# Half of up for the next expert held in a second buffer and copied under a mask; softmax's reciprocal moved to ScalarE

## What was changed

Two things are changed. In the routed part the loads of chunks 6 and 7 are gone. A second buffer `wn` of 128 x 8192 bf16 takes the second half of up of the next expert with one indirect DMA, issued in block b after its other loads and after the copy for block b; it moves data where b is the first block of its expert. Ahead of each block VectorE copies `wn` into chunks 6 and 7 of `w` with eight `copy_predicated` of 1024 columns, under a mask that is set where the block is the first of its expert: two copies ahead of each of its two evictions of down, four behind them. TensorE waits for the copies (`v_cp`) at the second half of up. The rows of `wn` and the mask are worked out with the routing. In attention ScalarE makes one over the row sums as exp(-ln(sum)) in two buffers, two pairs behind a unit's last pair, in place of VectorE's `reciprocal`. The rest of the diff renames semaphores.

```diff
@@ -23,7 +23,7 @@
 NTL = NB
 NTHR = -(-T // BLK)
 ROWS_A = NE * 6 * 128
-ROWS_B = NE * 6 * 128
+ROWS_B = NE * 4 * 128
 SKIP = 65536.0
 PAD = 8192
 SCALE = float(1.0 / np.sqrt(128.0))
@@ -31,6 +31,7 @@
 NEG = -1e30
 I32 = mybir.dt.int32
 U32 = mybir.dt.uint32
+MASK = mybir.dt.uint16
 
 
 def prep_shared(ins):
@@ -72,10 +73,9 @@
 
     g, u = half(ins["L0_ffn_rg"]), half(ins["L0_ffn_rw1"])
     s["rwa"] = np.concatenate([g[:, 0], u[:, 0], g[:, 1]], axis=1).reshape(ROWS_A, 4096)
-    s["rw"] = np.concatenate(
-        [u[:, 1], ins["L0_ffn_rw2"].reshape(NE, 8, 128, 4, 512).transpose(0, 3, 2, 1, 4
-                                                                          ).reshape(NE, 4, 128, 4096)],
-        axis=1).reshape(ROWS_B, 4096)
+    s["rwu"] = u[:, 1].transpose(0, 2, 1, 3).reshape(NE * 128, 8192)
+    s["rw"] = ins["L0_ffn_rw2"].reshape(NE, 8, 128, 4, 512).transpose(0, 3, 2, 1, 4
+                                                                      ).reshape(ROWS_B, 4096)
     s["sw"] = chunks(ins["L0_ffn_sg"], ins["L0_ffn_sw1"], ins["L0_ffn_sw2"], NSH)
 
     s["sw2"] = np.ascontiguousarray(
@@ -126,6 +126,7 @@
     ("wa", [128, 16, 16], F32),
     ("rwa", [ROWS_A, 4096], F32),
     ("rw", [ROWS_B, 4096], F32),
+    ("rwu", [NE * 128, 8192], F32),
     ("sw", [NSH * 24 * 128, 2048], F32),
     ("sw2", [512, 8192], F32),
     ("rb", [NE, 2048], F32),
@@ -212,7 +213,7 @@
         self.ropet = at("ropet", R + 33 * K + 512, 512, BF16)
         self.wo_sb = at("wo_sb", Q, 4 * 8192, BF16)
         self.PT = at("PT", R, 4 * 1024, BF16)
-        self.rl = at("rl", R + 8 * K, 512, F32)
+        self.rl = at("rl", R + 8 * K, 2 * 512, F32)
         self.bo = at("s_bo", R + 38 * K + 512, D, BF16, 1)
         self.x3 = at("x_t3", P + 64 * K, 2 * D, F32)
         self.ao = at("ao", P + 80 * K, 2 * D, F32)
@@ -248,7 +249,7 @@
         Z = C + 8 * K
         self.xg = at("xg", Z, D, BF16)
         self.gt = at("gt", Z + 12 * K, 2 * 512, BF16)
-        self.widx = at("widx", Z + 14 * K, NB * 6, U32)
+        self.widx = at("widx", Z + 14 * K, NB * 10, U32)
         E = Z + 17 * K
         W = E + 12 * K + 256
         self.tmp = at("dtmp", W, 12 * 256, F32)
@@ -260,9 +261,12 @@
         self.tb32 = at("tb32", E, 2048, F32, 96)
         self.w = at("w", W, 24 * 2048, BF16)
         self.xT = at("xT", L, 2 * DT * BLK, BF16)
-        self.hb = at("hb", L + 16 * K, 1024, BF16)
-        self.hbT = at("hbT", L + 18 * K, 1024, BF16)
-        self.ys = at("ys", L + 24 * K, 2 * D, F32)
+        self.hb = at("hb", L + 8 * K, 1024, BF16)
+        self.hbT = at("hbT", L + 10 * K, 1024, BF16)
+        self.wn = at("wn", L + 12 * K, 8192, BF16)
+        self.pidx = at("pidx", Z + 4 * K, NB + 1, U32)
+        self.first = at("first", Z + 4 * K + 512, NB, MASK)
+        self.ys = at("ys", L + 32 * K, 2 * D, F32)
         self.ds = at("ds", W, 4 * 8192, BF16)
         self.hT = [at("hT0", L + 48 * K, 8192, BF16), at("hT1", W + 64 * K, 8192, BF16)]
         self.yg = at("yg", L, 2 * 2 * D, F32)
@@ -590,18 +594,36 @@
                 e.wait_ge(s.p_av, p - 3)
             e.activation(self.PT[:, (p % 4) * 1024:(p % 4 + 1) * 1024], self.sps[p % 2],
                          AF.Exp, scale=SCALE).then_inc(s.a_ex, 1)
+            for u in range(len(self.UNITS)):
+                if self.last_pair(u) + self.LAG == p:
+                    self.scalar_inverse(e, u)
+        for u in range(len(self.UNITS)):
+            if self.last_pair(u) + self.LAG >= self.NPAIR:
+                self.scalar_inverse(e, u)
+
+    def last_pair(self, u):
+        return (self.ENDS[u] + 1) // 2 - 1
+
+    def scalar_inverse(self, e, u):
+
+        s = self.s
+        rl = self.rl[:, (u % 2) * 512:(u % 2 + 1) * 512]
+        e.wait_ge(s.p_av, self.last_pair(u) + 1)
+        if u >= 2:
+            e.wait_ge(s.v_yn, u - 1)
+        e.activation(rl, self.lp[u % 2], AF.Ln).then_inc(s.a_rl, 1)
+        e.wait_ge(s.a_rl, 2 * u + 1)
+        e.activation(rl, rl, AF.Exp, scale=-1.0).then_inc(s.a_rl, 1)
 
     def vector_att(self, e):
         s = self.s
         for u, (qi, kv) in enumerate(self.UNITS):
             e.wait_ge(s.p_av, (self.ENDS[u] + 1) // 2)
-            if u >= 1:
-                e.wait_ge(s.v_yn, u)
-            e.reciprocal(self.rl, self.lp[u % 2]).then_inc(s.v_rl, 1)
-            e.wait_ge(s.v_rl, u + 1)
+            e.wait_ge(s.a_rl, 2 * u + 2)
             e.tensor_tensor(self.group(qi, kv),
                             self.avp[u % 2].rearrange("p (h t) -> p h t", h=4),
-                            self.rl.rearrange("p (h t) -> p h t", h=4),
+                            self.rl[:, (u % 2) * 512:(u % 2 + 1) * 512].rearrange(
+                                "p (h t) -> p h t", h=4),
                             ALU.mult).then_inc(s.v_yn, 1)
 
 
@@ -948,20 +970,43 @@
         e.wait_ge(s.v_dp, 27)
         e.tensor_scalar(eb, eb, float(NE - 1), None, ALU.min).then_inc(s.v_dp, 1)
         e.wait_ge(s.v_dp, 28)
-        same, row = a[:, 64:64 + NB], a[:, 128:128 + NB]
+        same, row, rowd = a[:, 64:64 + NB], a[:, 128:128 + NB], a[:, 192:192 + NB]
         e.wait_ge(s.x1_out0, 128)
         e.wait_ge(s.x1_out1, 128)
-        e.tensor_tensor(same[:, 1:NB], eb[:, 1:NB], eb[:, 0:NB - 1], ALU.is_equal
-                        ).then_inc(s.v_dp, 1)
+        e.memset(same[:, 0:1], 0.0)
+        e.tensor_tensor(same[:, 1:NB], eb[:, 1:NB], eb[:, 0:NB - 1], ALU.is_equal)
+        e.tensor_scalar(rowd, eb, 512.0, None, ALU.mult).then_inc(s.v_dp, 1)
         e.tensor_scalar(row, eb, 768.0, None, ALU.mult).then_inc(s.v_dp, 1)
         e.wait_ge(s.v_dp, 30)
-        e.scalar_tensor_tensor(row[:, 1:NB], same[:, 1:NB], SKIP, row[:, 1:NB],
-                               ALU.mult, ALU.add).then_inc(s.v_dp, 1)
+        e.scalar_tensor_tensor(rowd, same, SKIP, rowd, ALU.mult, ALU.add)
+        e.scalar_tensor_tensor(row, same, SKIP, row, ALU.mult, ALU.add).then_inc(s.v_dp, 1)
         e.wait_ge(s.v_dp, 31)
-        e.tensor_tensor(self.widx.rearrange("p (j c) -> p j c", c=6),
-                        row.unsqueeze(2).broadcast_to([128, NB, 6]),
+        w3 = self.widx.rearrange("p (j c) -> p j c", c=10)
+        e.tensor_tensor(w3[:, :, 6:10], rowd.unsqueeze(2).broadcast_to([128, NB, 4]),
+                        self.ccol[:, 0:4].unsqueeze(1).broadcast_to([128, NB, 4]), ALU.add)
+        e.tensor_tensor(w3[:, :, 0:6], row.unsqueeze(2).broadcast_to([128, NB, 6]),
                         self.ccol.unsqueeze(1).broadcast_to([128, NB, 6]), ALU.add
                         ).then_inc(s.v_wi, 1)
+        ends = end.unsqueeze(1).broadcast_to([128, NB, 16])
+        e.wait_ge(s.v_wi, 1)
+        e.scalar_tensor_tensor(c3, c3, 1024.0, ends, ALU.mult, ALU.add).then_inc(s.v_wi, 1)
+        e.wait_ge(s.v_wi, 2)
+        e.tensor_reduce(rowd, c3, AXX, ALU.min).then_inc(s.v_wi, 1)
+        e.wait_ge(s.v_wi, 3)
+        e.tensor_tensor(c3, rowd.unsqueeze(2).broadcast_to([128, NB, 16]), ends, ALU.is_ge
+                        ).then_inc(s.v_wi, 1)
+        e.wait_ge(s.v_wi, 4)
+        e.reduce_sum(row, c3, AXX).then_inc(s.v_wi, 1)
+        e.wait_ge(s.v_wi, 5)
+        e.tensor_scalar(row, row, 128.0, None, ALU.mult).then_inc(s.v_wi, 1)
+        e.wait_ge(s.v_wi, 6)
+        e.scalar_tensor_tensor(row, same, SKIP, row, ALU.mult, ALU.add)
+        e.tensor_scalar(rowd, eb, 128.0, None, ALU.mult).then_inc(s.v_wi, 1)
+        e.wait_ge(s.v_wi, 7)
+        e.tensor_tensor(self.pidx[:, 0:1], rowd[:, 0:1], self.ccol[:, 0:1], ALU.add)
+        e.tensor_tensor(self.pidx[:, 1:NB + 1], row, self.ccol[:, 0:1].broadcast_to([128, NB]),
+                        ALU.add)
+        e.tensor_scalar(self.first, same, 0.0, None, ALU.is_equal).then_inc(s.v_wi, 1)
 
     def vector_rows(self, e):
 
@@ -1147,12 +1192,16 @@
         last_a = e.to_reg(ROWS_A - 1)
         last_t = e.to_reg(T - 1)
         last_y = e.to_reg(2 * T - 1)
+        last_p = e.to_reg(NE * 128 - 1)
+        last_d = e.to_reg(ROWS_B - 1)
         self.gpsimd_rows(e, 0, last_t)
         e.wait_ge(s.cv_out, 16 * 96)
         for b in range(NB):
             for c in range(12):
                 if c == 8 and b + 1 < NB:
                     self.gpsimd_rows(e, b + 1, last_t)
+                if c in (6, 7):
+                    continue
                 if b >= 1 and c < 8:
                     e.wait_ge(s.p_gu, 4 * (b - 1) + c // 2 + 1)
                 elif b >= 1:
@@ -1161,12 +1210,15 @@
                     e.wait_ge(s.v_sg, 64)
                     e.wait_ge(s.h_out0, 128)
                     e.wait_ge(s.h_out1, 128)
+                    e.wait_ge(s.v_wi, 8)
+                    self.gpsimd_next(e, 0, last_p)
+                k = c if c < 6 else c - 2
                 e.indirect_dma_start(
                     out=self.w[:, c * 4096:(c + 1) * 4096], out_offset=None,
                     in_=self.rwb if c < 6 else io["rw"],
                     in_offset=bass.IndirectOffsetOnAxis(
```

(42 more changed lines are left out.)

## What the kernel has to compute

```
x = x + layernorm(attention(layernorm(x)))   # [8, 2048, 2048], 16 query heads, 4 key/value heads, causal, rotary
x = x + layernorm(ffn(layernorm(x)))
def ffn(x):                                  # 16 routed experts, 2 shared; D = 2048, F = 1024
    aff = sigmoid(x @ wa);  topk_p, topk_i = top_k(aff, 2);  topk_p /= sum(topk_p)
    expert(x) = (gelu(x @ g + gb) * (x @ w1 + b1)) @ w2 + b2
    routed = sum over the token's two experts of topk_p * expert(x)
    return x + shared(x) + routed
```

## Where the time went without the edit

| what | value |
|---|---|
| time, median of 3 runs | 3425.07 us (3413.57 to 3454.18) |
| the profiled execution | 3426.64 us, span of its slowest core 3425.1 us |
| TensorE matmul busy | 2916.0 us (85%) |
| VectorE busy | 1122.2 us (33%) |
| ScalarE busy | 695.0 us (20%) |
| GpSimd busy | 852.3 us (25%) |
| chain that ended last | PE 52%, DMA 29%, DVE 9%, issue 5% |

### Profiler output for the unedited kernel

One profiled execution on the slowest core, in us unless ns is written; L12 is line 12 of the kernel. 1 busy time (PEld: TensorE's weight loads), 2 busy tenths in 40 slices (PEclk: granted clock), 3 DMA queues, 4 the chain that ended last, 5 costly groups with the idle time before them and its releaser, 6 DMA issues.

```text
span 3425.1 us, 38494 instructions; the slowest of 8 cores (3388.5 to 3425.1 us)
## 1 busy us (share of the span) xinstructions
PE 2916.0 (85%) x13830; PEld 1307.9 (38%) x14086; DVE 1122.2 (33%) x1677; ACT 695.0 (20%) x882; POOL 852.3 (25%) x891
## 2 busy tenths in 40 slices
PE   6999978899989998989888978878885799779884
PEld 3444433344334443434334433333332344333331
DVE  6444455665445420211111111111110121114566
ACT  4222355675333300001000000000000000001111
POOL 0000100000000004001445534444442355431222
PEclk9999999999999999999999989889997899999997
DMA  8488799999556665978846597883799827788785
GB/s 231 73 111 114 114 134 108 110 110 115 146 163 167 168 130 77 131 141 190 230 110 194 147 203 202 203 194 78 190 242 220 196 61 165 152 197 281 280 294 197
DMA packets 140455, 562.57 MB, mean 164 GB/s; under 512 B 68572, under 2 KB 77020, under 8 KB 92224
## 3 DMA queue, kind: packets, MB, share of 16 engines
q0 software_dynamic: 110048, 400.67, 62.7%
q1 hardware_dynamic: 30224, 159.42, 13.5%
HBM read 1316.49 MB, written 208.71 MB: 445 GB/s over the span
## 4 chain that ended last, share of the span: by engine, by line
PE 52%; DMA 29%; DVE 9%; issue 5%; POOL 3%; ACT 2%; another core or an unknown queue 1%; SPq 0%; DVEq 0%; POOLq 0%; ACTq 0%
DMA w<-rw,widx 16%; PE f_ps L1244 12%; PE f_ps L1075 9%; PE qkv_ps L459 8%; PE f_ps L1259 6%; PE av_ps L580 3%; PE l_ps L578 3%; DMA yg<-y_scratch 3%; PE s_ps L566 3%; PE f_ps L642 3%; DMA x_scratch<-ao 3%; DMA w<-rwb_scratch,widx 3%; DVE rl L600 2%; DMA h_scratch<-hst 2%; DMA x_t<-x 1%
## 5 line engine op out<-in xcount | busy, mean ns | idle before, releaser
L1244 PE MATMUL f_ps<-w,xT 128*128 128x512 bf16 x2960 | 695.3, 388 | 60.3 <-DMA w<-rw,widx 36.7
L1259 PE MATMUL f_ps<-w,hbT 128*128 128x512 bf16 x1457 | 398.8, 435 | 200.2 <-DMA w<-rw,widx 170.7
L1075 PE MATMUL f_ps<-qT,ring 128*128 128x512 bf16 x2005 | 448.1, 383 | 30.7 <-DVE hst L1110 17.4
L1244 PEld LDWEIGHTS f_ps<-w,xT 128*128 128x128 bf16 x3008 | 296.6, 99 | 439.1 <-issue 103.7
L1164 POOL DMA_INDIRECT w<-rw,widx x282 | 279.4, 991 | 517.3 <-PE f_ps L1259 373.1
L1164 POOL DMA_INDIRECT w<-rwb_scratch,widx x282 | 281.2, 997 | 281.3 <-PE f_ps L1244 205.0
L1259 PEld LDWEIGHTS f_ps<-w,hbT 128*128 128x128 bf16 x1504 | 153.8, 106 | 425.7 <-issue 300.4
L591 ACT ACTIVATE PT<-s_ps 128x1024 bf16<-128x1024 f32 x272 | 278.5, 1024 | 162.4 <-PE s_ps L566 162.4
L1075 PEld LDWEIGHTS f_ps<-qT,ring 128*128 128x128 bf16 x2048 | 201.5, 99 | 275.4 <-issue 40.0
L1292 DVE TENSOR_TENSOR hb<-f_ps,gt 128x512 bf16<-128x512 f32 x94 | 65.0, 692 | 720.0 <-PE f_ps L1244 414.4
L459 PE MATMUL qkv_ps<-ln1T,wslot 128*128 128x512 bf16 x1255 | 275.1, 379 | 2.3 <-ACT vsb L384 0.9
(11 more groups left out here) (179 smaller groups left out, 2260.4 us busy)
## 6 DMA issues: line engine op xcount, KB each, us to landing
rwb_scratch<-rwa POOLq DMA_DIRECT2D x96, 1024.0 KB, 33.1
x_t<-x SPq DMA_DIRECT2D x32, 1024.0 KB, 10.4
yg<-y_scratch SPq DMA_DIRECT2D x16, 2048.0 KB, 13.4
ring<-sw POOLq DMA_DIRECT2D x32, 512.0 KB, 20.1
x_scratch<-ao SPq DMA_DIRECT2D x16, 1024.0 KB, 10.6
xe<-x_scratch SPq DMA_DIRECT2D x16, 1024.0 KB, 9.4
out<-o SPq DMA_DIRECT2D x16, 1024.0 KB, 4.8
wslot<-wq POOLq DMA_DIRECT2D x16, 512.0 KB, 7.7
```

What stands on the lines that cost most here:

```text
L1075: m = e.matmul(self.fps[2 + G % 4], w[:, i * 128:(i + 1) * 128], self.ln2T[:, i * T + tc * 512:i * T + (tc + 1) * 512], start=(i == 0), st ...
L1244: m = e.matmul(self.fps[q], self.xT[:, x0 + i * BLK:x0 + (i + 1) * BLK], self.w[:, q * 8192 + i * 512:q * 8192 + (i + 1) * 512], start=Fal ...
L1259: m = e.matmul(self.fps[4 + dc % 2], self.hbT[:, fg * 128:(fg + 1) * 128], self.w[:, (8 + dc) * 4096 + fg * 512: (8 + dc) * 4096 + (fg + 1 ...
```

## Timing with the edit

Change in run time: +4.4%.

The changed kernel is slower: the ratio to the kernel before is 1.0435, 95% interval 1.0364 to 1.0506. The median of its four runs is 3631.51 us against 3419.86 us, and the profiled execution took 3559.45 us, with a span of 3557.9 us on its slowest core. In some executions one half of the chip (cores 0 to 3 or 4 to 7) is granted a lower clock and takes some per cent longer; a ratio leaves those executions out, here two of the four, and where none is left no ratio is given.

The account below looks back on a forecast made before the run. The prediction took the load of an expert's weights, with saturated DMA engines, to bound the routed part. It summed 3425 + 45 (changes of expert) - 28 (attention) to about 3442 us and predicted 3444 us, range 3405 to 3490.

Parts of the forecast that it names:

- The half loaded ahead must land before VectorE evicts down column 1: Routed part, change of expert: all 12 chunks' bytes must still land inside the expert's first block, before TensorE's down column 3.
- Two copies and the eviction behind the landing: Routed part: copies of 1.0 to 1.4 us each plus the eviction, about 3 us x 15 changes of expert, +45 us.
- The first expert's +12 us and the last one's -12 us cancel: Routed part: first expert also loads the second's half (+12 us), the last loads none ahead (-12 us); no net change.
- The copies in other blocks fit VectorE's idle time: Routed part: masked copies in blocks that don't follow a change of expert fit VectorE's idle time; no term in the sum.
- Attention gains about 28 us: Attention: ScalarE passes replace VectorE's 3358 ns reciprocal; of 51.0 us of TensorE's wait 20 to 25 us remain.
- The strongest way to the other side: Routed part: half-expert lands before column 1's eviction, 12 us less wait in 15 changes; about 3217 us; faster by over 1%: 0.12.

## Afterwards

### Why the prediction was wrong

The forecast was 3444 us (its sum gives 3442), within 1% of the time before; the kernel is 4.4% slower. **Main cause of the measured outcome:** the masked copies. They are 438.6 us of VectorE, at 1220 ns each, in front of evictions and of GpSimd's next issues. With the same loads and waits but copies 16 columns wide, the ratio fell from 1.0435 to 1.0199 and the routed blocks took 1495 us in place of 1568: 73 of the 102 us that this stage had lost. And the ahead load brought nothing to pay for them, because its bytes were waited for in the same block as before: without them a block after a change of expert took 34.3 us, with them 46.1.

Point by point:

- *The half loaded ahead must land before VectorE evicts down column 1 of the expert's first block, so no byte leaves the wait.* Right. TensorE's wait for `w` in the down products went from 170.7 to 44.6 us, and 245.2 us of waiting for the eviction took its place. Taking the bytes away shortened a block after a change by 11.8 us, against 12 us that two float32 chunks cost.
- *Two copies and the eviction behind the landing cost about 3 us, times 15 changes, +45 us.* Right in kind, too small. The two copies took 2.3 us as estimated, but a block after a change grew from 41.2 to 46.1 us, 4.9 us, or 73 us for 15. With copies 16 columns wide the ahead load also landed 2.1 us earlier (37.6 against 39.7 us into the block). Sending two chunks of the next burst ahead of the wait for the copies moved the first chunk 2.0 us earlier and left the landing at 39.6, so the late first chunk by itself isn't the reason, and the reason isn't known.
- *The first expert's +12 us and the last one's -12 us cancel.* This step failed. The last change got 11.2 us shorter on core 0, as said, but the first block 25.6 us longer. The sum counted only the second expert's half. The first expert's own half was issued, in the kernel before, 34 us ahead of TensorE's first routed product (1592.7 and 1626.7 us of core 0's span); now it goes behind the end of the shared experts, at the place of chunk 8, because `wn` shares memory with their input. By the price of two float32 chunks that is another 12 us, an estimate; no run took it alone.
- *The copies in other blocks fit VectorE's idle time.* This is the step that failed most. VectorE had the time, but TensorE and GpSimd did not have the slack. The late blocks waited for ahead loads that move nothing and that stand behind a cast of shared weights (7.09 us in one such wait; on core 0 two blocks of 24.3 us took 32.8 and 31.4), and with copies 16 columns wide the same two took 24.4 and 24.3. And on one half of the chip the blocks without a load took up to 2 us more (core 5: 26.7 us each against 24.6 before and 24.7 with copies 16 columns wide), 45 us for 22 of them, while core 0 stayed at 24.6. It shows as TensorE's wait for VectorE's product `hb`: 90.7 us on core 5 against 23.9 before and 24.7 with the narrow copies, and 24.8 on core 0. The slowest core decides the time, and it was of that half. Why one half only stays open.
- *Attention gains about 28 us, because ScalarE becomes the limit of short units and 20 to 25 us of wait remain.* Mis-sized, and then given back. The wait for the inverse fell by 36.4 us (51.0 to 14.6), the granted clock in attention rose from 0.96 to 1.00, and the stage lost 46.8 us. But the DMA engines are full through all of attention in both kernels (share 1.00 over 380 us), with the bf16 copies of the routed weights. A shorter attention leaves more of them undone, and the output product's transfers share the engines with them: in 80 us early in that stage the copies' queue held 74.5% of the DMA engines, where it had held 30.1%, and an `x_scratch` transfer took 46.7 us from issue to landing, where the median had been 11.6. ScalarE's waits for `x_scratch` went from 39.2 to 72.6 us, and the stage from 301.9 to 334.0 us, in the kernel with the attention part alone as well (334.5 us). The forecast never looked at that stage. The attention part alone is worth 0.9% (ratio 0.9908, 0.9841 to 0.9975).
- *The strongest way to the other side, 3217 us, with the ahead load in time.* It didn't happen: VectorE waited for it 20 times in the changed kernel, 346.0 us. Even with no bytes to land the profiled execution took 3371 us.

The sum in the runs' numbers, in the mean of cores 0 to 2: 58 us at the changes of expert up to block 36, 14 us for the first block and the last change, 23 us in the other blocks from 37 on, and -3 us in the rest, together the 92 us that the routed stage lost there. On core 5, the slowest, it is 81, 1, 28 and 45 us, together 155: the copies' cost in blocks without a load, put at nothing, is most of what sets this core apart. Attention and the stage behind it give back about 15.

What moved with the place of the wait: with all eight copies put behind both evictions the wait for the eviction was gone, but 106.6 us of waits for bf16 chunks and 130.4 us for `hbT` came, and the routed blocks took 1571 us on one half of the chip and 1517 us on the other (1558 and 1591 in the changed kernel).

### What to carry to other kernels

Before a load is made ahead, look at where the instruction that waits for it stands in its engine's order; here VectorE waited for it in the very block whose load it was to shorten. A copy "in idle time" must be checked against what stands behind it on its engine and against every engine that waits for it, in the blocks where it does nothing too. And before counting a gain, look at whether the DMA engines were full in that stage: here they were, and the next stage paid 32 of 47 us.

### What the runs showed of the hardware

- `copy_predicated` of 128 x 1024 bf16 under a broadcast 16-bit mask took 1215 to 1229 ns on the slowest core, whether or not the mask let anything through; VectorE's copy of 128 x 1024 bf16 from PSUM took 685 ns.
- GpSimd's indirect issues of float32 chunks beside such copies took 1329 ns in the mean and up to 2.0 us, and its issues of row gathers (`xg`) up to 3.4 us; with copies of 16 columns they took 988 ns in the mean and at most 1.1 us. The Trainium skill ("SBUF — State Buffer", section "SBUF: two separate sides") says that VectorE and GpSimd share a port pair as an exclusive lock, which a VectorE operation with two inputs in SBUF takes only against a GpSimd operation that reads SBUF. These numbers agree with a lock; no run here shows whether the issues read SBUF.
- ScalarE's Ln and Exp of 128 x 512 took 593 and 629 ns, 1.2 us together, where VectorE's reciprocal took 3358 ns. No table load appears in attention. The Trainium skill ("ScalarE: Activation LUTs", section "Table sets: the hidden batching unit") names one set that holds both functions; the trace agrees.
- An indirect DMA whose rows are all out of bounds isn't free to wait for: behind a cast that writes 2048 KB it was reported after 7.09 us of waiting, in the same block with copies of 16 columns after 1.2 us.
- Blocks with identical work ran 1 to 3 us slower on one half of the chip while the wide copies were in: on cores 4 to 7 in the changed kernel, with the ahead loads' bytes taken out on cores 0 to 3 (25.6 to 27.4 us, against 24.6 us on core 5). No run here tells why.
